# The nine products of one row in four summed by TensorE instead of VectorE, in a convolution that runs before a graph-attention mixture of experts

## The edit

The products of row 0 of each chunk go to a third buffer. TensorE sums them with nine matmuls against the identity into 128 columns of bank 7, ScalarE copies the sum into `inv[:, 0]`, and VectorE no longer reduces row 0. `sum_row` stands after the token transposes in TensorE's order, and `take_row` after the copy of the tokens in ScalarE's. Three semaphores are added; three others are merged into `small_ready` or dropped.

```diff
-        prod2 = sb("prod", [P, 2 * TAPS], F32, early)
+        prod2 = sb("prod", [P, 3 * TAPS], F32, early)
...
+        row_sum = bank[7][:, P:P + C]
+
+        def prod_of(r):
+            slot = r % 2 if r else 2
+            return prod[:, slot * TAPS:(slot + 1) * TAPS]
...
+            def sum_row(i):
+                pe.wait_ge(row_weighed, i + 1)
+                if some(i - 1):
+                    pe.wait_ge(node_ready, i - 1)
+                taps = prod_of(0).rearrange("p (o k) -> p o k", k=KK)
+                for k in range(KK):
+                    last = pe.matmul(row_sum, ident[:, :], taps[:, :, k], start=k == 0, stop=k == KK - 1)
+                last.then_inc(row_summed, 1)
+
             def node_products(i, u):
                 pe.wait_ge(tnT_ready, i + 1)
+                pe.wait_ge(row_taken, i + 2 if more(i, 1) else PAIRS * CHUNKS)
...
                 if some(i):
                     turn_tokens(i - 1)
+                sum_row(i)
                 if more(i, 2):
                     conv_products(i + 2, u)
...
+            def take_row(i):
+                act.wait_ge(row_summed, i + 1)
+                if some(i):
+                    act.wait_ge(conv_done, i)
+                act.activation(inv[:, 0], row_sum, ACT.Copy).then_inc(row_taken, 1)
...
                 if some(i):
                     take_tokens(i - 1, 1 - u, turn if u else turn - 1)
+                take_row(i)
                 if more(i, 2):
                     conv_copies(*after(q, c, 2), u)
...
-                products(c, u, 0)
+                products(c, u, 0).then_inc(row_weighed, 1)
                 if some(i):
                     inverse(1, i - 1)
                 flush()
                 if some(i):
                     shifts(1)
-                reduction(0)
                 products(c, u, 1)
...
                 dve.wait_ge(xb_in[u], 32 * (turn + 1))
+                dve.wait_ge(row_taken, i + 1)
                 dve.tensor_tensor(xb[:, u], xb[:, u], inv[:, :], ALU.add)
```

More of the change, by code:

```diff
@@ L330, in metaformer_block @@
          w_psum, w_ready, conv_done, root2, scaled2, normed2, turned2, tnT_ready,
-         node_psum, node_ready) = sems(
+         node_psum, node_ready, row_weighed, row_summed, row_taken) = sems(
             "stats1 root1 scaled1 normed1 turned1 xnT_ready r_psum rT_ready xi_psum xi_ready "
             "w_psum w_ready conv_done root2 scaled2 normed2 turned2 tnT_ready "
-            "node_psum node_ready")
+            "node_psum node_ready row_weighed row_summed row_taken")
         xa_in, xb_in, x2_out, tnT_out = (sems(f"{n}0 {n}1") for n in
@@ L337, in metaformer_block @@
         (node_stored, node_back, last_in, ends_ready, total_in, ends_turned, sinks_turned, counted,
-         prev_zero, sources_ready, wide_counted, scat_placed,
-         grid_ready, starts_scattered) = sems(
+         sources_ready, wide_counted, scat_placed,
+         starts_scattered) = sems(
             "node_stored node_back last_in ends_ready total_in ends_turned sinks_turned counted "
-            "prev_zero sources_ready wide_counted scat_placed "
-            "grid_ready starts_scattered")
+            "sources_ready wide_counted scat_placed "
+            "starts_scattered")
         rows_in, adw_in = (sems(f"{n}0 {n}1 {n}2 {n}3") for n in ("rows_in", "adw_in"))
@@ L352, in metaformer_block @@
         agg_got = [sem(f"agg_got{q}") for q in range(ROUTES)]
-        (ones_ready, own_scored, own_weighed, joined, join_weighed, agg_var, agg_root, top_ready, top_weighed,
+        (own_scored, own_weighed, joined, join_weighed, agg_var, agg_root, top_ready, top_weighed,
          hid_psum, hid_ready, y_psum, y_taken, y_scaled, routed, mixed) = sems(
-            "ones_ready own_scored own_weighed joined join_weighed agg_var agg_root top_ready top_weighed "
+            "own_scored own_weighed joined join_weighed agg_var agg_root top_ready top_weighed "
             "hid_psum hid_ready y_psum y_taken y_scaled routed mixed")
@@ L628, in _ @@
             sp.wait_ge(keys_stored, 32)
-            sp.wait_ge(prev_zero, 1)
+            sp.wait_ge(small_ready, 3)
             for k in (0, 1):
@@ L991, in _ @@
             pe.wait_ge(late_loaded, 16 * len(late_params()))
-            pe.wait_ge(ones_ready, 1)
+            pe.wait_ge(small_ready, 3)
             pe.wait_ge(bias_placed, 16 * 9)
@@ L1051, in _ @@
             act.wait_ge(params_loaded, 16 * len(params()))
-            act.wait_ge(small_ready, 1)
+            act.wait_ge(small_ready, 3)
             act.activation(bn[:, 5:6], bn[:, 4:5], ACT.Sqrt, bias=eps[0:CR, 2:3]).then_inc(bn_root, 1)
@@ L1308, in _ @@
             dve.memset(most[:, :], float(EDGES))
-            dve.memset(keyb[:, 0, 0:1], 0).then_inc(prev_zero, 1)
+            dve.memset(keyb[:, 0, 0:1], 0).then_inc(small_ready, 1)
             for k in (0, 1):
@@ L1312, in _ @@
                 dve.tensor_scalar(edge_target[:, k], edge_target[:, k], SRC_BITS, None, ALU.logical_shift_left)
-            dve.memset(ones[:, :], 1.0).then_inc(ones_ready, 1)
+            dve.memset(ones[:, :], 1.0).then_inc(small_ready, 1)
             flush()
@@ L1374, in products @@
                 patch = xi[:, ds((ROWS * c + r) * 3 * C, TAPS)]
-                to = prod[:, r % 2 * TAPS:(r % 2 + 1) * TAPS]
+                to = prod_of(r)
                 return dve.tensor_tensor(to.rearrange("p (g f k) -> p g f k", g=GROUPS, k=KK),
@@ L1381, in reduction @@
             def reduction(r):
-                dve.tensor_reduce(inv[:, r], prod[:, r % 2 * TAPS:(r % 2 + 1) * TAPS].rearrange("p (o k) -> p o k", k=KK),
+                dve.tensor_reduce(inv[:, r], prod_of(r).rearrange("p (o k) -> p o k", k=KK),
                                   AX.X, ALU.add)
@@ L1617, in find_positions @@
                 flush()
-                dve.tensor_scalar(posi[:, :], pos[:, :], SKIP, None, ALU.add).then_inc(grid_ready, 1)
+                dve.tensor_scalar(posi[:, :], pos[:, :], SKIP, None, ALU.add)
             for i in range(3):
```

## What the kernel has to compute

```python
r = relu(((xn @ Wr + br) - mean) * rsqrt(var + BN_EPS) * gamma + beta)   # xn: layer norm of x
w = (r @ Ws + bs).reshape(B, H, W, G, 1, KK)        # G = 16, KK = 9
xi = xn @ Wi + bi
patches = stack of the 9 shifted copies of xi       # reshaped to (B, H, W, G, F // G, KK)
out = sum(w * patches, axis=-1)                     # 9 products are summed for each channel
x = x + out
```

## Baseline

| what | us |
|---|---|
| time, median of 3 runs (2800.27 to 2801.69) | 2801.37 |
| span of the profiled execution | 2797.8 |
| VectorE busy | 2125.7 |
| GpSimd busy | 1205.9 |
| TensorE busy, matmuls | 1005.1 |
| ScalarE busy | 779.9 |

### Profiler output for the unedited kernel

How to read it: one execution, slowest core, us unless ns; L and a number is a source line. 1 busy time by engine, 2 the same in 40 slices (tenths; PEclk the granted TensorE clock), 3 DMA queues, 4 the chain that set the end, 5 groups by cost and what they waited for, 6 DMA issues and landing times.

```text
span 2797.8 us, 22266 instructions
## 1 busy us (share of the span) xinstructions
PE 1005.1 (36%) x4867; PEld 677.9 (24%) x4867; DVE 2125.7 (76%) x4081; ACT 779.9 (28%) x1624; POOL 1205.9 (43%) x1234
## 2 busy tenths in 40 slices
PE   5777777499932110079633333341000000000000
PEld 3445545266621110046422222220000000000000
DVE  5999899999979994799588899895654313822888
ACT  3555555244421010034332322331100000000443
POOL 0000000000000003777777777777777777736740
PEclk8776677599965555589866666665555555555555
DMA  2222324992200002123212121214212112332676
GB/s 63 72 68 72 76 71 161 393 148 75 78 31 0 0 0 24 27 61 87 70 39 44 39 44 39 44 42 57 36 20 24 20 19 15 47 42 83 190 247 224
DMA packets 259502, 202.29 MB, mean 72 GB/s; under 512 B 101592, under 2 KB 207445, under 8 KB 258902
## 3 DMA queue, kind: packets, MB, share of 16 engines
q1 hardware_dynamic: 189766, 114.21, 17.7%
q0 software_dynamic: 46336, 44.61, 8.6%
q10 hardware_dynamic: 23314, 42.60, 4.7%
HBM read 94.51 MB, written 107.07 MB: 72 GB/s over the span
## 4 chain that ended last, share of the span: by engine, by line
POOL 38%; DVE 16%; issue 15%; PE 13%; DVEq 11%; DMA 3%; ACT 2%; SPq 0%; ACTq 0%; POOLq 0%
POOL sb_rows_g L782 36%; PE bank L1022 4%; DVE sb_xi L1677 4%; PE bank L1012 3%; DVEq L1693 3%; DVE sb_inv L1382 2%; DVEq L1413 2%; PE bank L938 2%; DVEq L1403 2%; DVE sb_xi L1684 1%; DVE sb_y_new L2170 1%; DVE sb_stats L1355 1%; DVE sb_y_new L2177 1%; DVEq L1408 1%; POOL sb_agg L782 1%
## 5 line engine op out<-in xcount | busy, mean ns | idle before, releaser
L782 POOL DMA_INDIRECT sb_rows_g<-scr_node,sb_srcs x1024 | 1001.6, 978 | 312.1 <-issue 312.1
L1684 DVE TENSOR_TENSOR sb_xi<-sb_xi 128x512 f32<-128x512 f32 (+2 forms) x852 | 427.5, 568 | 45.3 <-ACT sb_xi L1171 31.1
L1001 PE MATMUL bank<-sb_ident,sb_xi 128*128 128x128 f32 x448 | 99.3, 410 | 531.2 <-DVE sb_xi L1684 280.2
L782 POOL DMA_INDIRECT sb_hid_y<-scr_level,sb_row_at x8 | 7.9, 984 | 602.1 <-DVE sb_row_at L1441 599.9
L1677 DVE TENSOR_TENSOR sb_xi<-sb_xi 128x1024 f32<-128x1024 f32 (+2 forms) x258 | 243.5, 944 | 26.1 <-ACT sb_xi L1176 9.2
L1022 PE MATMUL bank<-sb_w,sb_hid_y 128*128 128x128 f32 x2048 | 262.6, 282 | 0.0
L1012 PE MATMUL bank<-sb_tnT_in,sb_w 128*128 128x512 f32 x512 | 241.3, 624 | 57.7 <-DVE sb_sinks L1789 33.5
L1678 DVE TENSOR_TENSOR sb_xi<-sb_xi 128x1024 f32<-128x1024 f32 (+2 forms) x258 | 246.0, 954 | 0.0
L1022 PEld LDWEIGHTS bank<-sb_w,sb_hid_y 128*128 128x128 f32 x2048 | 238.3, 192 | 29.0 <-issue 29.0
L1194 ACT ACTIVATE sb_hid_y<-bank,sb_b1c 128x512 f32<-128x512 f32 x256 | 163.6, 691 | 235.7 <-PE bank L1012 233.8
L1001 PEld LDWEIGHTS bank<-sb_ident,sb_xi 128*128 128x128 f32 x448 | 85.5, 216 | 543.3 <-DVE sb_xi L1684 286.6
(11 more groups left out here) (339 smaller groups left out, 2132.6 us busy)
## 6 DMA issues: line engine op xcount, KB each, us to landing
scr_expert_out<-sb_y_new ACTq DMA_DIRECT2D x64, 512.0 KB, 3.8
sb_y_in<-scr_expert_out SPq DMA_DIRECT2D x32, 1024.0 KB, 6.8
scr_state<-sb_zeros POOLq DMA_DIRECT2D x6, 4096.0 KB, 54.7
sb_rows_g<-scr_node,sb_srcs POOLq DMA_INDIRECT x1024
scr_state<-sb_state SPq DMA_DIRECT2D x16, 768.0 KB, 6.1
scr_tnT<-sb_tnT SPq DMA_DIRECT2D x34, 256.0 KB, 2.0
sb_tnT_in<-scr_tnT ACTq DMA_DIRECT2D x34, 256.0 KB, 2.6
sb_xa<-in_x SPq DMA_DIRECT2D x64, 128.0 KB, 2.5
```

The source lines that it names most:

```text
L782: pool.indirect_dma_start(to, None, table, bass.IndirectOffsetOnAxis(ap=index, axis=0), **kw).then_inc(s, 16)
L1001: last = pe.transpose(bank[b][:, m * P:(m + 1) * P], src[:, (4 * b + m) * P:(4 * b + m + 1) * P], ident[:, :])
L1684: last = dve.tensor_tensor(vb[:, :, d, :, c], va[:, :, d, :, 0], va[:, :, d, :, 1], ALU.min if c == d else ALU.max)
```

## Forecast, written ahead of the run

The convolution was taken as bound by VectorE with a TensorE-ScalarE ring close behind, which the sums would make the limit: 57 + 22 = 79 us of loss, less a few microseconds from the clock, giving 2873 us (2843 to 2903).

## Timing with the edit

The kernel now needs 2.1% more time.

The changed kernel takes 2871.76 us (median of 4 runs, 2859.49 to 2877.08) against 2800.82 us of the kernel before on the same chip: the ratio is 1.0209 (95% interval 1.0168 to 1.0251), so it is slower by 2.1%. The profiled execution spans 2857.7 us against 2797.8 us, 59.9 us more.

A forecast was written before the change was run, and what follows sets the result against it.

The forecast's parts named there:

- ring: Convolution: TensorE and ScalarE wait on each other in turn, 14.1 us of a 14.6 us chunk, half a microsecond to spare.
- VectorE would gain nothing: Convolution: the reduction of 1.35 us a chunk taken off VectorE becomes waiting there.
- 43 us in all, were VectorE the only limit: Convolution: one VectorE reduction of 1.35 us a chunk removed; with VectorE staying the limit, 2758 us; faster by over 0.2%: chance 0.07.
- Nine sums would take 2.7 us at the full clock.: Nine float32 products on TensorE ahead of the convolution products: 2.7 us at full clock, about 5 us at half clock.
- Five chunks at the half clock would lose 4.5 us each, 22 us in all.: Convolution chunks at TensorE's half clock, about five, where TensorE already ends last: each about 4.5 us longer, 22 us.
- if the busier TensorE keeps its clock up: Convolution: added TensorE work may hold its clock up and give back a few microseconds.
- ScalarE's copy of the sum hid, as forecast: Convolution: ScalarE's copy of 128 columns hides behind TensorE's next products.
- 57 us for the usual chunks: Convolution: some 26 chunks each 2.2 us longer, as the ring takes 16.8 us against 14.6 us now.

## Review

### Why the prediction was right

Forecast were 2873 us (2843 to 2903) and slower, measured 2871.76 us, slower. The main cause was the forecast one: TensorE and ScalarE go round in a ring, since ScalarE's norms stand behind its copy of TensorE's last product and TensorE's first transposes stand behind the norms, and that ring had half a microsecond to spare beside VectorE. The nine sums were put into it, in series: they cost 4.1 us a chunk, of which a product at the higher clock gave 0.8 us back and the slack took up about half a microsecond, so that the usual chunk went from 14.60 to 17.32 us. On another chip, where the kernel before took 2809.04 us, the kernel with the sums added and VectorE's reduction kept took 2870.59 us, with a chunk of 17.22 us; with VectorE relieved and the same sums moved ahead of the transposes, where TensorE stood idle, it took 2776.02 us.

- **VectorE would gain nothing** ("43 us in all, were VectorE the only limit"). Right. VectorE stands 3.69 us a chunk for ScalarE in the changed kernel. With its reduction left out and nothing added (the output then lacks that row), the kernel took 2804.24 us against 2809.04 us, a ratio of 0.9972 (0.9940 to 1.0004): a usual chunk took 14.02 us, the length of the ring, for 14.60 us, and three more chunks at the half clock took that gain back.
- **Nine sums would take 2.7 us at the full clock.** This term was too small: they took 4.14 us. It was scaled from three products whose moving operand lies in neighbouring elements and which ran at the full clock. The sums read every ninth element, which took 4.34 us for 18 passes whatever the clock (mean 0.50 to 0.84); and they stand right behind TensorE's wait, where the granted clock is 0.50, so that even from neighbouring elements they mostly took 3.4 to 4.05 us, and 2.67 us only where the clock averaged about 0.8. On the read, the Trainium skill's page "SBUF — State Buffer", section "Door 1: The DMA port swizzle", states that accesses run at full bandwidth within a 16-byte line and that each one that crosses to a new line pays a penalty; a step of nine float32 values is 36 bytes, and the passes agree: 4.34 us against 4.05 us at the half clock, and against 2.67 us where the clock averaged about 0.8.
- **Five chunks at the half clock would lose 4.5 us each, 22 us in all.** This was wrong in number and in sign: the trace has three such chunks, and their 19.2 to 19.7 us became 17.1 to 17.5 us. Besides, the product of 512 columns ahead of the convolution products, which took 1.51 to 1.92 us, wholly or mostly at the half clock, now takes 1.05 us in 27 of the 30 chunks from 40 us on (0.80 us less from it to the next product in the chunk shown). The prediction had named this way ("if the busier TensorE keeps its clock up") and given it a few microseconds. That the added products do it, and not VectorE's relief, is shown by the two halves of the change: with the products alone no chunk took 19 us, with the relief alone six did, and the product of 512 columns still took 1.58 us or more.
- **The sum.** Worked from the chunk shown: 4.14 - 0.80 = 3.34 us more on TensorE; the ring was 14.1 us and is 17.2 us. ScalarE's copy of the sum hid, as forecast: it took 0.28 us from 235.41, while TensorE's product of 512 columns ran from 235.30 to 236.35. The 62.1 us more from the first root to the last are made up so: the 26 usual chunks went from 14.60 to 17.32 us and lost 71 us, the three long ones gained 6 us and the last two 2 us. Forecast were 57 us for the usual chunks and 22 us of loss for the others, less a few: two terms wrong in opposite ways, 2.7 us for 4.14 us, and a loss where the clock gave something back. That they cancel, so that the total came within 2 us, is luck; the mechanism and the sign are not.

On the clock, the Trainium skill's page "TensorE: Matmul & The Clock Gate", section "What's actually happening", states that TensorE is throttled by default and that activity releases it. The traces agree: with 4.1 us of products more in each chunk the mean granted clock of the whole span rose from 0.65 to 0.67, and that of the stretch from 54 to 480 us, within the convolution, from 0.72 to 0.80.

### What to carry to other kernels

Before work is moved to an engine that looks less busy, follow its own ring: the time it works in one turn plus the time it stands for the engine that feeds it. Here the ring was 14.1 us of a 14.6 us chunk while the page showed TensorE at about three quarters, so the moved work went onto the path at full length. Where in that engine's order the work is put decides: with VectorE relieved in both, the same nine products cost 2% in the middle of the ring and brought 1.2% in front of the wait. And scale a product's price from rows with the same read pattern, at the clock that the trace shows at that very place.

### What the runs showed of the hardware

- A float32 product of 128 by 128 that reads every ninth element (two passes a product; 18 passes in 4.34 us, 0.24 us each) gained nothing from a higher clock, at means from 0.50 to 0.84; from neighbouring elements 18 passes took 2.67 us at a mean of about 0.8 and 4.05 us at 0.50 (0.15 and 0.225 us each).
- More work on TensorE raised its clock where it mattered: the product of 512 columns took up to 1.92 us in the kernel before, at the half clock, and 1.05 us at the full clock behind the added sums. And with VectorE faster and TensorE's work unchanged, the chunks that ran at the half clock throughout went from three to six, which took back what the shorter chunks gave. Why just these chunks fall to it, no run here tells.
